# Main products of a chunk ordered by output half instead of by pair of operands

**Profile.** One profiled execution on the slowest core, in us unless ns is written; L12 is line 12 of the kernel. 1 busy time (PEld: TensorE's weight loads), 2 busy tenths in 40 slices (PEclk: granted clock), 3 DMA queues, 4 the chain that ended last, 5 costly groups with the idle time before them and its releaser, 6 DMA issues.

```text
span 398.3 us, 7380 instructions
## 1 busy us (share of the span) xinstructions
PE 389.5 (98%) x2386; PEld 357.6 (90%) x2386; DVE 269.8 (68%) x648; ACT 228.8 (57%) x586; POOL 136.8 (34%) x131
## 2 busy tenths in 40 slices
PE   7999999999999999999999999999999999999993
PEld 4889987888889899999999999999999999999992
DVE  4687639665337677777677677677677677677676
ACT  4654223323427566666666666666666766766653
POOL 0003216543939343433343342333333243242100
PEclk9999999999999999999999999999999999999997
DMA  7995624558989998888879788796888879788122
GB/s 247 396 399 214 146 70 143 211 174 274 256 313 273 315 290 237 269 215 287 237 222 267 220 250 231 257 250 210 260 224 280 205 264 259 197 269 261 69 80 79
DMA packets 43440, 92.78 MB, mean 233 GB/s; under 512 B 5099, under 2 KB 5099, under 8 KB 42763
## 3 DMA queue, kind: packets, MB, share of 16 engines
q1 hardware_dynamic: 42539, 90.75, 74.8%
q10 hardware_dynamic: 864, 1.57, 1.1%
HBM read 65.03 MB, written 27.27 MB: 232 GB/s over the span
## 4 chain that ended last, share of the span: by engine, by line
PE 95%; ACT 1%; DMA 1%; DVE 1%; issue 1%; DVEq 0%; ACTq 0%
PE psum L434 51%; PE psum L354 24%; PE psum L461 4%; PE psum L468 4%; PE psum L462 4%; PE psum L467 4%; PE psum L379 3%; PE psum L447 2%; DMA wkT_raw<-in_wkT 1%; PE psum L414 1%; ACT tanh_sb L612 1%; DVE gx L783 0%; DVE prod_sb L791 0%; DVE out_sb L805 0%; ACT wqT L499 0%
## 5 line engine op out<-in xcount | busy, mean ns | idle before, releaser
L434 PE MATMUL psum<-ws,xT 128*128 128x296 f32 (+1 forms) x1536 | 225.1, 301 | 0.0
L434 PEld LDWEIGHTS psum<-ws,xT 128*128 128x128 f32 x1536 | 216.7, 189 | 5.5
L837 POOL TENSOR_TENSOR xT<-x_raw,xT 128x512 fp32r<-128x512 f32 x64 | 82.6, 1293 | 145.1 <-ACT xT L620 145.1
L783 DVE SCALAR_TENSOR_TENSOR gx<-psum,rinv,gx 128x512 f32<-128x512 f32 x64 | 48.0, 750 | 45.8 <-PE psum L462 45.8
L612 ACT ACTIVATE tanh_sb<-gx 128x512 f32<-128x512 f32 x64 | 40.4, 632 | 50.1 <-DVE gx L783 50.1
L791 DVE SCALAR_TENSOR_TENSOR prod_sb<-tanh_sb,psum 128x512 f32<-128x512 f32 x64 | 44.0, 688 | 26.0 <-ACT tanh_sb L612 26.0
L580 ACT ACTIVATE gx<-psum 128x512 f32<-128x512 f32 x64 | 38.4, 600 | 38.0 <-DVE sc L759 38.0
L805 DVE SCALAR_TENSOR_TENSOR out_sb<-prod_sb,out_factor,x_rows 128x512 f32<-128x512 f32 x64 | 50.3, 786 | 0.4 <-issue 0.3
L620 ACT ACTIVATE xT<-x_raw 128x512 fp32r<-128x512 f32 x60 | 37.1, 619 | 2.5 <-PE psum L434 2.5
L354 PE MATMUL psum<-wv,ctxT 128*128 128x512 f32 x120 | 30.0, 399 | 0.0
L354 PE MATMUL psum<-wg,vT 128*128 128x512 f32 x120 | 29.6, 393 | 0.0
(11 more groups left out here) (79 smaller groups left out, 425.3 us busy)
## 6 DMA issues: line engine op xcount, KB each, us to landing
x_rows<-in_x SPq DMA_DIRECT2D x32, 512.0 KB, 6.5
out_y<-out_sb SPq DMA_DIRECT2D x64, 256.0 KB, 2.9
x_raw<-in_xT SPq DMA_DIRECT2D x62, 256.0 KB, 5.4
v_dram<-v_st SPq DMA_DIRECT2D x20, 512.0 KB, 3.6
v_ext<-v_dram SPq DMA_DIRECT2D x32, 320.0 KB, 5.9
v_ext<-v_dram SPq DMA_DIRECT2D x16, 192.0 KB, 6.9
ctxT_raw<-in_ctxT SPq DMA_DIRECT2D x4, 640.0 KB, 10.7
ctx_rows<-in_ctx SPq DMA_DIRECT2D x4, 640.0 KB, 6.0
```

What stands on the lines that cost most here:

```text
L434: last = pe.matmul(ps[:, h, 2 * h:HN], xT[b % 2][:, s, c, q], ws[b % 2][:, m, c, h, 2 * h:HN], start=(c == 0 and (s, m) == PRODUCTS[0]), s ...
L783: dve.scalar_tensor_tensor(gx[:, n % 3, :], vgate_ps[n % 2][:, :], rinv[:, n % T:n % T + 1], gx[:, n % 3, :], ALU.mult, ALU.add).then_inc( ...
L837: pool.tensor_tensor(dst, src, f32(hi_), ALU.subtract).then_inc(made, 1)
```

**Timings so far.**

| what | value |
|---|---|
| time, median of 3 runs (lowest to highest) | 398.96 us (398.9 to 399.13) |
| the profiled execution, its time | 400.09 us |
| its span | 398.3 us |
| TensorE products (PE), busy | 389.5 us, 98%, x2386 |
| weight loads (PEld), busy | 357.6 us, 90%, x2386 |
| VectorE, ScalarE, GpSimd, busy | 68%, 57%, 34% |
| chain of waits, share of TensorE | 95% |
| of it main products, L434 | 51% |
| of it products of the preparation, L354 | 24% |
| of it products with the values, L461, L462, L467, L468 | 4% each |
| mean granted TensorE clock | 0.995 |

**Computes.**

```python
qp = q @ Wq + bq                      # q: (16, 512, 512)
kp = k @ Wk + bk                      # k = v: (16, 77, 512)
vp = v @ Wv + bv
w = softmax(einsum('bqd,bkd->bqk', qp, kp) / sqrt(512))
x = einsum('bqk,bkd->bqd', w, vp)
gate = concatenate((qp, x), axis=-1) @ Wg + bg
x = x * mask[..., None]
x = x * sigmoid(gate)
return x + q
```

**Patch.** The loop over the two halves goes outside the loop over the three operand pairs. Before, the order in a chunk is: high by high in half 0, half 1, high by low in half 0, half 1, low by high in half 0, half 1. After, it is all three in half 0, then all three in half 1.

```diff
                 for c in chunks:
                     if n % T == 0:
                         pe.wait_ge(xT_lo, b * C + c + 1)
-                    for s, m in PRODUCTS:
-                        for h in range(2):
+                    for h in range(2):
+                        for s, m in PRODUCTS:
                             last = pe.matmul(ps[:, h, 2 * h:HN], xT[b % 2][:, s, c, q], ws[b % 2][:, m, c, h, 2 * h:HN],
                                              start=(c == 0 and (s, m) == PRODUCTS[0]), stop=(c == C - 1 and (s, m) == PRODUCTS[2]))
```

**Predicted.** The prediction took TensorE to bound the kernel, with only the spacing between products able to change. Its sum was 1536 products times about 0 ns, giving 399.0 us, range 397.9 to 401.5.

**After the run.** Run time stayed within half a per cent, up by 0.4%.

| | before | after |
|---|---|---|
| time, median of 22 runs (lowest to highest) | 399.2 us (398.59 to 402.78) | 400.81 us (400.03 to 402.27) |
| ratio, 95% interval | | 1.004 (1.0031 to 1.005) |
| the profiled execution: its time, its span | 400.09 us, 398.3 us | 400.54 us, 398.7 us |
| from one tile to the next, profiled | 4.287 us | 4.311 us |

What follows compares the result with a forecast made beforehand.

Steps and rivals of the forecast that it cites:

- an outcome that had been given a chance of 0.22: Whole kernel: slower by over 0.2%, chance 0.22, against 0.62 for within 0.2% and 0.16 for faster.
- the sum: Main products: 1536 times about 0 ns of changed spacing, giving 399.0 us.
- What bounds the kernel: TensorE, on the chain of waits for 95% of the span and busy for 98%; only spacing between products can act.
- four products in a row with the same weights: Main products of a chunk: each has its own weight load despite shared weights, so no load is saved or added.
- The spacing of before: 18 main products from 250.99 to 253.50 us: 139 ns each for 295 columns, 123 ns columns and 16 ns overhead.
- the forecast's narrower products that stay in one bank: 132 products of 390 and 468 columns, near 18 ns over their columns; the twelve of 468 columns, 22 ns over.
- The strongest way to slower: Narrow products into the same bank wait for the accumulator: 5 ns more on 1024 products, 5 us, 404 us.

Runs made afterwards that it cites:

- in pairs: Kernel before, chunk reordered: half 0 high by high, high by low; half 1 the same two; then low by high in each half; 400.4 us, ratio 1.0025.

**Why the prediction was right in most steps and missed the time's direction.**

The forecast was 399.0 us, no change, with a range of 397.9 to 401.5; 400.81 us lies in the range, but 0.4% above the kernel before, an outcome that had been given a chance of 0.22. That the range holds it is owed to its width and not to the sum, which gave no change.

What bounds the kernel: right. The forecast said that only the spacing of TensorE's products can change the time. In the profiles a tile of 24 main products and five others takes 4.287 us before and 4.311 after; times 64 tiles that is 1.57 us of the 1.6 measured, and no wait was added.

The forecast said that four products in a row with the same weights save nothing, as each still has its own weight load, and that breaking them up costs nothing: right, and shown. With the weights in the new order and banks and widths in the old one, the kernel took 399.34 us, ratio 1.0002 (0.9988 to 1.0015); its tiles were as long as before, 4.287 us, and each of the 29 distances between starts in a tile was the same to 0.1 ns.

The sum, the 1536 main products times about 0 ns: this step failed. It put at nothing what another order of the banks does to the spacing, because in the preparation products of 512 columns stand 227 ns apart, whether the banks rotate or stay. A mean over 16 and 48 wide products has no say on a nanosecond in another stream, and 1.6 us over 1536 products is one nanosecond each. In a tile, 18 main products stand between the turning product, which turns the probabilities, and the products with the values; from the second of them to what follows the last, the spacing grew from 134.7 to 136.5 ns.

The spacing of before was misread too. The forecast had 139 ns a product, 16 over its columns, by dividing the whole run of 18 main products, 2.51 us from the first start to the start of what follows. That holds the 0.22 us between the first start and the second, part of which belongs to the turning product: the first of the 18 starts only 0.03 us after it, less than the 53 ns of its 128 columns. Without it a main product took 134.7 ns, 12 over its columns. So the forecast's narrower products that stay in one bank, 18 and 22 ns over their columns, were not near this stream but 6 and 10 ns above it. They had 390 and 468 columns and other operands, so they give no price for the change, but they gave no ground for zero either.

The Trainium skill, "TensorE: Matmul & The Clock Gate", section "Back-to-back issue gap", has the warm gap of an isolated product as columns / 2.4 + 2.5 ns. An estimate by that for 295 columns is 125 ns, and it would be the same in any order. This case's trace doesn't agree: at a granted clock of 1.00 the products of this stream stood 134.7 ns apart, and the order moved it. The same section says that in a stream of weight loads and products both set the spacing together; no run here separates the share of the loads.

The strongest way to slower was that products in a row into the same bank stand 5 ns further apart, 5 us in all, 404 us and so above the end of the forecast's own range: the kernel did get slower, but by 1.6 us, and the mechanism doesn't bear the time. That the sign came out is luck as far as the runs show. With both halves swapped in the old order, so that banks and widths alternate at every product, the kernel took 401.2 us, ratio 1.0045 (1.003 to 1.0061), as slow as the change. With both halves 296 columns wide, the alternating order took 401.71 us and the order by half 401.07 us, so there the banks in a row were no dearer.

The main cause of the measured 1.6 us, then, is that each main product stands about one nanosecond further from the next, because the change left a sequence of banks and widths that happens to run fast. Weights as before with banks and widths in threes took 401.03 us, ratio 1.0045, which places the whole cost in that sequence and none in the weights. Seven others were timed, and all were slower than the one that starts with 296 columns and alternates: 1.0022 (banks in threes, widths alternating), 1.0025 (in pairs), 1.0029 (banks alternating, widths in threes), 1.0045 (alternating, halves swapped), 1.005 and 1.0075 (equal widths, by half and alternating; 0.0016 of each is the further columns) and 1.0057 (by half, halves swapped). The profiled tiles say the same: 4.287 us for that sequence, 4.307 to 4.333 for all the others. Their surplus times 64 tiles agrees with the medians within 0.5 us, and within 0.7 for banks alternating with widths in threes (2.0 us by the tiles, 1.3 by the medians), so the slower sequences can't be ranked finely among themselves. In the old sequence every run of 18 in the chain of waits has the same length, 2.43 us; after, they vary from 2.44 to 2.46. An even length isn't what makes it fast: with equal widths in the old order all are 2.47.

What stays open is why that sequence is fast. No run shows what makes up the 12 ns that a main product takes beyond its columns. The sequences also differ in the addresses at which a product starts to read and to write, 8 bytes apart for the two widths, and the runs don't take width and address apart.

**What to carry to other kernels.**

In a stream of some 1500 products without a gap, one nanosecond of spacing is 0.4% of this kernel, and a reorder with no change in work can cost it. Time such orders rather than argue them; and before naming a cause such as the same bank in a row, time an order that keeps the supposed cause away and moves something that should be indifferent, as the swap of the halves did. To read such a difference from two profiles, divide the distance of a product that comes once a tile by the number of tiles: this gave 4.287 and 4.311 us where the spans (398.3 and 398.7 us) hid it behind a start that differed by 0.7 us and a wait that differed by 0.4. And take the cost of one product from starts inside a run of its kind: the first distance behind another kind of product can hold part of that one's cost, as the 0.22 us behind the turning product did.

**What was not expected of the hardware.**

Two further columns on 768 of 1536 products, 0.64 us at 2.4 GHz, cost 2.5 us by the medians (399.2 to 401.71 us): the tile grew by 47 ns where the columns account for 10. Swapping two independent products in each pair cost 1.9 us. And the spacing of a fixed sequence repeats closely: with the weights reordered but banks and widths as before, a tile of 4.287 us stayed 4.287 us, and each of its 29 distances between starts stayed the same to 0.1 ns, averaged over 50 tiles, though the main ones differ among themselves by up to 8 ns.
